# A transformer block with two attention layers and experts: expert sums moved to VectorE, 16-head low halves to GpSimd, every order of work rewritten

**Trace summary.** How to read it: one execution, slowest core, us unless ns; L and a number is a source line. 1 busy time by engine, 2 the same in 40 slices (tenths; PEclk the granted TensorE clock), 3 DMA queues, 4 the chain that set the end, 5 groups by cost and what they waited for, 6 DMA issues and landing times.

```text
span 138.9 us, 3947 instructions; the slowest of 8 cores (135.3 to 138.9 us)
## 1 busy us (share of the span) xinstructions
PE 119.1 (86%) x1485; PEld 90.5 (65%) x1485; DVE 96.2 (69%) x217; ACT 87.3 (63%) x185; POOL 94.5 (68%) x168
## 2 busy tenths in 40 slices
PE   6956386988999969798999999699999999999970
PEld 2223373777878658686868877488786767776740
DVE  0328688566877978677757879999786895585351
ACT  3308636586564888556375655585889689767930
POOL 8844484269999598889864278508647437887863
PEclk9999969999999999999999999999999999999996
DMA  3899799972210111820000061000000000010102
GB/s 103 195 256 272 216 282 290 345 232 114 67 56 0 50 63 11 237 99 0 0 0 5 0 172 59 0 0 9 0 0 0 5 2 5 0 38 0 33 5 66
DMA packets 6398, 11.41 MB, mean 82 GB/s; under 512 B 992, under 2 KB 2424, under 8 KB 6380
## 3 DMA queue, kind: packets, MB, share of 16 engines
q1 hardware_dynamic: 6380, 11.16, 27.5%
HBM read 10.70 MB, written 0.46 MB: 80 GB/s over the span
## 4 chain that ended last, share of the span: by engine, by line
PE 53%; DVE 14%; POOL 11%; DMA 8%; issue 6%; ACT 5%; POOLq 1%; SPq 1%; DVEq 0%
PE quad L338 21%; PE path_ps L338 17%; DMA ctf<-in_ctx_T 5%; PE quad L584 4%; POOL p_lo L1458 3%; DMA xres<-in_x 3%; POOL ln_rs L1447 3%; PE quad L460 2%; POOL ln_ve L1444 2%; PE quad L565 2%; POOL ln_sh L1450 2%; DVE mx L1249 2%; DVE linw_lo L1085 1%; DVE mx L1167 1%; ACT xn L825 1%
## 5 line engine op out<-in xcount | busy, mean ns | idle before, releaser
L1529 POOL TENSOR_TENSOR xres<-xres,lin 112x256 f32<-112x256 f32 x32 | 26.2, 824 | 10.9 <-ACT lin L921 9.5
L921 ACT ACTIVATE lin<-quad,cgS 112x256 f32<-112x256 f32 x32 | 13.2, 477 | 6.3 <-PE quad L338 4.4
L1444 POOL TENSOR_SCALAR ln_ve<-ln_mv 112x1 f32<-112x1 f32 x16 | 5.2, 326 | 15.6 <-DVE ln_mv L1142 15.0
L825 ACT ACTIVATE xn<-xres,ln_sh,ln_rs 112x255 f32<-112x255 f32 (+1 forms) x16 | 9.6, 598 | 4.9 <-POOL ln_sh L1450 4.8
L1458 POOL TENSOR_TENSOR p_lo<-pT,p_hi 125x896 f16<-125x896 f32 (+1 forms) x8 | 11.8, 1501 | 1.2 <-ACT p_hi L853 1.2
L338 PE MATMUL quad<-wexs_hi,xT_hi 128*112 128x512 f16 x32 | 12.4, 388 | 0.0
L338 PE MATMUL quad<-wexs_hi,xT_lo 128*112 128x512 f16 x32 | 12.1, 379 | 0.0
L338 PE MATMUL quad<-wexs_lo,xT_hi 128*112 128x512 f16 x32 | 12.1, 379 | 0.0
L1447 POOL TENSOR_TENSOR ln_rs<-ln_ve,cst 112x1 f32<-112x1 f32 x16 | 9.9, 617 | 3.0 <-DMA cst<-in_consts 0.5
L413 PE MATMUL path_ps<-cst,xn 112*128 112x112 f32 x32 | 6.3, 280 | 6.0 <-ACT xn L825 5.9
L1249 DVE TENSOR_REDUCE mx<-quad 112x8 f32<-112x896 f32 x8 | 8.6, 1088 | 2.8 <-PE quad L565 2.8
(11 more groups left out here) (208 smaller groups left out, 456.7 us busy)
## 6 DMA issues: line engine op xcount, KB each, us to landing
wex<-in_w_exp SPq DMA_DIRECT2D x4, 512.0 KB, 7.1
ctf<-in_ctx_T SPq DMA_DIRECT2D x4, 375.0 KB, 6.3
keys<-in_ctx_n SPq DMA_DIRECT2D x4, 375.0 KB
lin<-in_w_lin SPq DMA_DIRECT2D x5, 256.0 KB, 6.0
last_ex<-in_last_rows SPq DMA_DIRECT2D x4, 256.0 KB, 8.7
last<-in_last_rows SPq DMA_DIRECT2D x1, 516.0 KB, 6.3
wqk<-in_w_qk SPq DMA_DIRECT2D x1, 512.0 KB, 7.6
xres<-in_x SPq DMA_DIRECT2D x4, 112.0 KB, 6.3
```

Source lines behind the costliest of these rows:

```text
L825: act.activation(xn[b][:, 0:w], xres[:, b, 0:w], ACT.Identity, bias=ln_sh[b][:], scale=ln_rs[b][:])\
L921: act.activation(part[:, e, :], shared("EFHI"[j], b)[0:LQ, 0, n * D:(n + 1) * D], ACT.Identity, scale=cgS[b][:, e:e + 1]).then_inc(weighed ...
L1444: pool.tensor_scalar(ln_ve[b][:], ln_mv[b][:, 1:2], EPS, None, ALU.add).then_inc(path.sem(b), 1)
L1529: pool.tensor_tensor(xres[:, b], xres[:, b], part[:, e, :], ALU.add).then_inc(added.sem(b), 1)
```

**Old kernel.**

| what | value |
|---|---|
| median of 3 runs | 143.11 us (140.43 to 143.71) |
| the profiled execution, its own time | 140.63 us |
| its span on the slowest core | 138.9 us (cores: 135.3 to 138.9) |
| TensorE busy | 119.1 us, 86% |
| VectorE busy | 96.2 us, 69% |
| ScalarE busy | 87.3 us, 63% |
| GpSimd busy | 94.5 us, 68% |
| chain of waits, by engine | TensorE 53%, VectorE 14%, GpSimd 11%, DMA 8%, issue 6%, ScalarE 5% |

**Task.**

```python
x = x + tanh(g_xattn[0]) * L0_xattn(layernorm(x), ctx)         # 4 heads, bias bo
x = x + tanh(g_ffn[0])   * L0_ffn(layernorm(x))                # W plus a low-rank product, bias b
x = x + tanh(g_xattn[1]) * L1_xattn(layernorm(x), ctx, ctx)    # one head
x = x + tanh(g_ffn[1])   * L1_ffn(layernorm(x))
# x: (32, 112, 256), ctx: (32, 375, 192), float32; layernorm: (x - mean) / sqrt(var + 1e-5)

def L1_ffn(x):
    q, k, v = heads(x @ W_qkv + b_qkv)                         # 16 heads of 16
    attn_out = softmax(q @ k.T / sqrt(16)) @ v
    gate = softmax(x @ W_gate + b_gate)                        # 8 experts
    combine = gate, kept for the two largest, 0 elsewhere
    expert_out = einsum("bsd,edf->bsef", x, W_experts) + b_experts
    return attn_out + einsum("bsef,bse->bsf", expert_out, combine)
```

**Modification.** The expert sums leave ScalarE and GpSimd: VectorE reads each expert's product in PSUM, multiplies it by its weight and adds it to the residual rows in one instruction (combine_experts), and the expert's bank is released by that instruction. The subtraction that makes the low halves of the 16-head probabilities (probs2_lo) goes from VectorE to GpSimd, and the addition of eps in each layer norm from GpSimd to VectorE (row_stats, rstd). The first K projection begins with its high halves before the low halves are ready. Each batch element's transposed context has a buffer of its own (two of them in the buffer of the expert weights), so that its load waits for nothing; the first expert weights wait for those two instead. The memsets are merged over batch elements. The order of loads, the TURNS and the call lists of all engines are rewritten.

```diff
@@ -42,10 +42,10 @@
 
 
 TURNS = (
-    "k1 v0 b1 a1 v1 d1 b2 k3 b3 a3 c3 G0 F0 t0 t1 G1 E1 F1 E2 q2 E3 H3",
-    "k1 v0 b1 a1 v1 d1 b2 k3 b3 a3 c3 s0 t0 t1 q1 p0 G2 G3 q2 H2 F3 p3",
-    "k0 a0 b0 c0 d0 k2 c1 a2 v2 c2 d2 A0 d3 v3 s0 H0 s1 q0 q1 p0 t2 s2 p1 H1 I1 p2 s3 t3 q3 p3 I3",
-    "k0 a0 b0 c0 d0 k2 c1 a2 v2 c2 d2 A0 d3 v3 E0 s1 q0 I0 t2 s2 p1 F2 p2 s3 t3 q3 I2",
+    "k1 v0 a1 d0 v1 a2 b2 c2 d2 A0 E0 t1 G2 F1 G3 q2 E3 p3 I3",
+    "k1 v0 a1 d0 v1 a2 b2 c2 d2 A0 v3 G0 t0 s0 G1 t1 s1 q1 p0 H1 E2 q2 H2 F3 q3 p3 I2",
+    "k0 a0 b0 b1 c0 k2 c1 d1 v2 k3 b3 a3 d3 c3 v3 t0 s0 F0 q0 s1 q1 p0 t2 s2 p1 F2 s3 p2 t3 q3",
+    "k0 a0 b0 b1 c0 k2 c1 d1 v2 k3 b3 a3 d3 c3 H0 q0 I0 E1 t2 s2 p1 I1 s3 p2 t3 H3",
 )
 
 
...
@@ -144,7 +144,9 @@
         wex_hi, wex_lo = pair("wexs", [P, KD, E, D])
 
 
-        ctf, kvs = sb("ctf", [P, 2, KD, LK]), sb("kvs", [P, 2, LK], F16)
+        ctf01, kvs = sb("ctf01", [P, 2, KD, LK]), sb("kvs", [P, NB, LK], F16)
+        ctf = [ctf01[:, b] for b in range(2)] + [wex[:, b].rearrange("p k e n -> p (k e n)")[:, 0:KD * LK].rearrange(
...
@@ -234,14 +240,13 @@
         st2 = [chains(f"st2{g}", "ps exp hi lo") for g in range(2)]
         pv2 = chains("pv2", "ps recip norm")
         moe = chains("moe", "ps0 ps1 ps2 ps3")
-        weighed = chains("weighed", "e0 e1 e2 e3 e4 e5 e6 e7")
         added = chains("added", "e0 e1 e2 e3 e4 e5 e6 e7 o")
 
 
         released = {"k": (kps, "lo"), "v": (vps, "lo"), "a": (sh0[0], "max"), "b": (sh0[1], "max"), "c": (st0[0], "exp"),
                     "d": (st0[1], "exp"), "A": (A_s, "lo"), "G": (vg_s, "exp"), "s": (sh2[0], "max"), "t": (sh2[1], "max"),
-                    "p": (st2[0], "exp"), "q": (st2[1], "exp"), "E": (weighed, "e1"), "F": (weighed, "e3"),
-                    "H": (weighed, "e5"), "I": (weighed, "e7")}
+                    "p": (st2[0], "exp"), "q": (st2[1], "exp"), "E": (added, "e1"), "F": (added, "e3"),
+                    "H": (added, "e5"), "I": (added, "e7")}
         turns = [bank.split() for bank in TURNS]
 
...
             def load_ctx_T(b):
-
-                if b >= 2:
-                    sp.wait_ge(*ctT[0].after("lo", b - 2))
-                    sp.wait_ge(*ctT[1].after("lo", b - 2))
-                sp.dma_start(ctf[:, b % 2], ctx_T[b]).then_inc(ct_in.sem(b), DMA)
+                sp.dma_start(ctf[b], ctx_T[b]).then_inc(ct_in.sem(b), DMA)
...
             def load_experts(j):
 
-                if j >= 2:
+                if j < 2:
+                    sp.wait_ge(*ctT[0].after("lo", j + 2))
+                    sp.wait_ge(*ctT[1].after("lo", j + 2))
+                else:
                     sp.wait_ge(*wex_s[j - 2].after("lo"))
...
             load_x(0)
-            sp.dma_start(cst[:], consts).then_inc(ident_in, DMA)
-            sp.dma_start(lin[:, WV], w_lin[:, WV]).then_inc(wv_in, DMA)
+            load_wk()
+            load_lora()
+            load_ident()
             load_ctx_T(1)
-            sp.dma_start(lin[:, WQ], w_lin[:, WQ]).then_inc(wq_in, DMA)
-            load_x(1)
-            sp.dma_start(c16[:], consts16).then_inc(consts_in, DMA)
-            sp.dma_start(kr[:], k_rows).then_inc(consts_in, DMA)
-            sp.dma_start(gate_in[:], gates).then_inc(gates_in, DMA)
+            load_wq()
+            load_x(2)
+            load_wv()
+            load_gates()
+            load_blin()
             load_ctx_T(2)
-            load_x(2)
-            sp.dma_start(lin[:, WO], w_lin[:, WO]).then_inc(wo_in, DMA)
-            sp.dma_start(stack_f[:], b_lin).then_inc(blin_in, DMA)
+            load_wo()
+            load_x(3)
+            load_wf()
+            load_consts()
             load_ctx_T(3)
-            load_x(3)
-            for t, w in ((ldT, lora_downT), (dax, down_aux), (luT, lora_upT), (uaT, up_auxT)):
-                sp.dma_start(t[:], w).then_inc(lora_in, DMA)
-            sp.dma_start(lin[:, WF], w_lin[:, WF]).then_inc(wf_in, DMA)
-            sp.dma_start(last[:], last_rows[:, 0:NR]).then_inc(wf_in, DMA)
-            for t, w in ((l1q, w_l1qT), (l1k, w_l1kT), (l1r, last_l1q), (wv1, w_l1v)):
-                sp.dma_start(t[:], w).then_inc(layer1_in, DMA)
-            for t, w in ((wqk, w_qk), (wvg, w_vg)):
-                sp.dma_start(t[:], w).then_inc(ffn1_in, DMA)
             load_experts(0)
+            load_layer1()
+            load_ffn1()
             load_experts(1)
-            load_ctx_n(0)
             load_ctx_n(1)
             load_ctx_n(2)
+            load_ctx_n(0)
+            load_experts(2)
             load_ctx_n(3)
...
             def project_k(b):
-                pe.wait_ge(*wk_s.after("lo"))
-                pe.wait_ge(*ctT[0].after("lo", b))
-                pe.wait_ge(*ctT[1].after("lo", b))
+                pe.wait_ge(*wk_s.after("hi"))
+                pe.wait_ge(*ctT[0].after("hi", b))
                 take("k", b)
-                for m in range(KD):
-                    end = group(shared("k", b)[:, m, 0:LK], kv_terms(WK, slice(m * P, (m + 1) * P), slice(0, LK), b, True))
+                o = shared("k", b)
+                terms = [kv_terms(WK, slice(m * P, (m + 1) * P), slice(0, LK), b, True) for m in range(KD)]
+                for n in range(5):
+                    if n == 1:
+                        pe.wait_ge(*ctT[0].after("lo", b))
+                    if n == 2:
+                        pe.wait_ge(*wk_s.after("lo"))
+                    if n == 3:
+                        pe.wait_ge(*ctT[1].after("lo", b))
+                    for m in range(KD):
...
             warm_up()
             project_k(0)
+            lora_1()
             rows_T(0, 0)
+            rows_T(0, 1)
             project_k(1)
-            rows_T(0, 1)
             project_q(0)
+            lora_2()
             scores0(0, 0)
+            project_v(0)
+            scores0(1, 0)
             project_q(1)
             rows_T(0, 2)
-            project_v(0)
-            scores0(1, 0)
-            lora_1()
             max0_T(0)
+            scores0(1, 1)
+            lora_3()
+            scores0(0, 1)
             scores0_T(0, 0)
-            scores0(1, 1)
-            lora_2()
...
             experts(3, 1)
             scores2_T(1, 2)
-            values2(0)
-            scores2_T(0, 2)
+            experts(1, 2)
             experts(2, 2)
             scores2(0, 3)
             experts(0, 3)
+            scores2_T(0, 2)
+            values2(0)
             scores2(1, 3)
+            experts(1, 3)
+            max2_T(3)
             values2(1)
-            max2_T(3)
-            experts(1, 3)
             scores2_T(1, 3)
             experts(2, 3)
-            experts(3, 2)
             scores2_T(0, 3)
             values2(2)
             experts(3, 3)
...
                 act.wait_ge(*ct_in.after("c", b))
-                if b >= 2:
-                    act.wait_ge(*ctT[1].after("lo", b - 2))
-                act.activation(kvs[HD0:P, b % 2], ctf[HD0:P, b % 2, 1, :], ACT.Copy, scale=SX).then_inc(ctT[1].sem(b), 1)
...
-            def weigh_experts(j, b):
-                act.wait_ge(*moe.after(f"ps{j}", b))
-                act.wait_ge(*gate_s.after("scaled", b))
-                for n in range(2):
-                    e = 2 * j + n
-                    if b:
-
-                        act.wait_ge(*added.after(f"e{e}", b - 1))
-                    act.activation(part[:, e, :], shared("EFHI"[j], b)[0:LQ, 0, n * D:(n + 1) * D], ACT.Identity,
-                                   scale=cgS[b][:, e:e + 1]).then_inc(weighed.sem(b), 1)
-
             ctxT_hi(0)
             wk_hi()
-            ctxT_hi(1)
+            normalise(0, 1)
+            keys_hi(0)
             normalise(0, 0)
             wq_hi()
+            ctxT_hi(1)
+            lora_t1()
+            xT_hi(0, 1)
+            xT_hi(0, 0)
+            tanh_gates()
             wv_hi()
-            keys_hi(0)
-            xT_hi(0, 0)
-            ctxT_hi(2)
-            normalise(0, 1)
             keys_hi(1)
-            xT_hi(0, 1)
-            tanh_gates()
...
@@ -1140,11 +1161,14 @@
                 dve.wait_ge(*path.after(f"n{n}.stats", b))
                 dve.nop(nofuse=True)
                 dve.bn_aggr(ln_mv[b][:], ln_st[b][:]).then_inc(path.sem(b), 1)
+                dve.wait_ge(*path.after(f"n{n}.mv", b))
+                ts(ln_ve[b][:], ln_mv[b][:, 1:2], EPS, None, ALU.add).then_inc(path.sem(b), 1)
+
...
-            def probs2_lo(g, b):
-                dve.wait_ge(*st2[g].after("hi", b))
-
-                dve.wait_ge(*(pv0.after("ps", b + 2) if b < 2 else pv2.after("ps", b - 2)))
-                tt(p2(p_lo, b)[:, 2 * g:2 * g + 2, :, 0:LQ].rearrange("p n i q -> p (n i) q"),
-                   p2T(b)[:, 2 * g:2 * g + 2].rearrange("p n i q -> p (n i) q"),
-                   p2(p_hi, b)[:, 2 * g:2 * g + 2, :, 0:LQ].rearrange("p n i q -> p (n i) q"), ALU.subtract).then_inc(st2[g].sem(b), 1)
+            def combine_experts(j, b):
+                dve.wait_ge(*moe.after(f"ps{j}", b))
```

(280 more changed lines are left out.)

275 lines of the change are left out of this document (129 added, 146 removed).

**Outcome.** The edit saved 3.5% of the run time.

The changed kernel takes 136.34 us (median of 10 runs) against 143.41 us (median of 10 runs of the kernel before). The ratio of the two kernels is 0.9653, 95% interval 0.9585 to 0.9721; on another chip, beside the experiments, it was 0.9592 (0.9483 to 0.9701). The ratios leave out runs in which one die was held at a lower clock, which the medians contain, so that 0.9653 is not the quotient of the medians (0.951); two of the experiments had too few others for a ratio, and for these the stretches of their traces speak. The two executions whose traces are compared here took 140.63 and 135.94 us: they are 4.7 us apart, where the medians are 7.1 apart.

The account below looks back on a forecast made before the run. TensorE was taken to bound the kernel over most of its length. Gains of 2.5, 1 and 1 us against 0.5 us of new waits made -4 us from 143.1: 139.0 us forecast, between 135.0 and 143.5.

Parts of the forecast that it names:

- the start: At the kernel's start, normalising first, beginning the K projection on high halves and wait-free later context loads would gain 2.5 us.
- the shorter norm handoff in the middle: In the middle, where GpSimd passes eps to itself, a shorter handoff of the norm would gain 1 us.
- the end: At the kernel's tail, ScalarE and one GpSimd addition would drop out, gaining 1 us.
- new waits for expert banks: In the last stage, TensorE would wait 0.5 us for expert banks that VectorE releases later.
- The strongest way to the other side: From 76 to 116 us, VectorE releases expert banks last: 6.4 us of waits, about 146 us; chance of slower 0.15.

**Why the sum was right and its parts were not.**

The forecast was 139.0 us, a gain of 4 us: 2.5 from the start, 1 from the shorter norm handoff in the middle, 1 from the end, less 0.5 of new waits for expert banks. The time came to 136.34 us, inside the range of 135.0 to 143.5, and on the side forecast. By the medians the gain is 7.1 us, by the ratio of 0.9653 it is 5.0, and the two traced executions differ by 5.3 in the mean span of their cores: 0.6 from the start, 2.7 from the middle, 2.1 from the last layer, nothing from the end. That the sum came near was luck in part: errors of both signs met in it.

**The main cause is TensorE's shorter wait for the norm in the middle of the kernel.** From the first matmul of the attention product layer1_A to the last group of the first feed-forward layer the kernel before took 27.53 us on every core and the changed one 24.85. Before, on a core at full clock, GpSimd was busy 23.34 of 27.5 us and half of the chain of waits lay on it. With the addition of eps put back on GpSimd alone, the stretch took 26.39 us: 1.5 of the 2.7 us hang on that one small instruction, which had stood in a nearly full list. The forecast priced this term at 1 us from the handoff and did not ask how full GpSimd's list was: this is the mis-sized step. The mean spans of the cores on one chip step the same way: 138.65 us for the kernel before, 136.96 with the start alone changed, 134.45 with start and middle changed, so that the middle is the largest of these steps too. The rest of its 2.7 us, about 1.1, had no term; it is put down to the order of the lists, which was not tested by itself. The move pays only with the new lists: with eps alone moved in the kernel before, GpSimd began its subtractions just ahead of a VectorE instruction that then stood still behind them, and the stretch grew to 30.37 us.

**The last layer won 2.1 us where the forecast booked a loss of 0.5.** The step said that TensorE, busy nearly throughout, had only 1.6 us of idle time there and would get new waits from a VectorE 89% busy. VectorE came to 49.36 of 58.8 us, 84%, and 32 sums to 15.3 us, as forecast (15.5); but no wait of TensorE for an expert bank is listed on any core, and its idle time fell from 1.8 to 0.4 us on a core at full clock. With the last layer alone put back as it was, it took 60.50 instead of 59.15 us. So 1.4 us are shown to come from the moves and their lists together. The rest of the 2.1 is not shown to be theirs: the old last layer took 61.20 us in the trace of the kernel before, with two cores at a granted clock of 0.97 there, but 60.20 us in the trace with the start alone changed, whose last layer is the same code. The two moves hang together: with only the sums returned to ScalarE and GpSimd the kernel took 149.91 us, as 24.5 us of additions met 14.9 us of low halves on GpSimd. The other half, only the low halves returned to VectorE, wasn't tried.

**By the traces, the start won less than its term.** The step named the right waits: TensorE's two idle times before the first normalised rows, 1.73 and 2.71 us, became one of 0.52 us. But by the mean over the cores layer1_A began only 0.6 us earlier (44.42 against 44.99). TensorE's idle time up to there fell by 2.5 us (from 9.0 to 6.5), as much as the forecast counted; but its busy time on the same 415 matmuls rose by 2.0 us (from 36.0 to 37.9). The clock goes with it: from 8 to 16 us the granted clock lay between 0.58 and 0.88 on the eight cores of the changed kernel and between 0.79 and 1.00 before; from 16 to 26 us it was 0.81 to 1.00 and 0.83 to 1.00. Summed as (1 - granted clock) x length over these two stretches, that is 3.0 us a core against 1.3, an estimate of 1.7 us that the clock took back from what the lists had won. The forecast had no term for it. How large the start's share of the time is stays open: 0.6 us by these two traces; 1.1 us by a trace with the start alone undone, which also lengthened the middle by 1.3 us; 1.7 us by the mean span of the cores with the start alone changed; and more by the ratio of that kernel to the one before, which goes by the slowest core: 0.9748 (0.9645 to 0.9851), or 3.6 us of 143.41. The slowest cores, which the first profile shows, suggest 2.0 us (46.49 and 44.49), but the cores of a single run differ by 2.6 us or more at that point.

**The end won nothing.** From the last matmul to the end of the span it is 3.80 us in both kernels: ScalarE's weighing lay beside the last value products, which still end on VectorE, one GpSimd addition and the store in both. The forecast took the last expert for the last work, though a value product comes behind it.

**The strongest way to the other side did not happen in the form described.** It had VectorE, nearly full, release the expert banks late, for 6.4 us of waits. None of these appeared. One long wait did appear on the slowest core, 2.2 us behind late expert weights in ScalarE's list; that core has no gain in the last layer (61.00 us against a mean of 61.20 before).

**What to carry to other kernels.**

Price an instruction by how full its engine's list is in the stretch, and not by its own duration: here 0.33 us of eps for each norm, on a GpSimd that was busy for 85% of the stretch, was worth 1.5 us to a TensorE that seemed to wait for ScalarE and VectorE. Such a move shifts what overlaps with what, so it has to be timed with the lists it will run in: with the old lists it cost 2.8 us. Cut the traces of all cores at points where both kernels have done the same work before giving the gain to a part; the slowest core alone put the start at 2.0 us where the mean has 0.6. Two moves that swap load between two engines are one change: with the sums alone put back, the kernel became 5% slower than the one before.

**What the runs showed of the hardware.**

An instruction of VectorE with two inputs in SBUF can stand still for as long as GpSimd reads. With eps alone moved in the kernel before, GpSimd's two subtractions began at 46.46 us, one right behind the other, and VectorE's split of weights at 46.51 us: it took 3.37 us, where the same instruction took 0.68 us in the kernel before. The Trainium skill ("SBUF — State Buffer", "Who interferes with whom") states that such an instruction contends with a GpSimd instruction that reads SBUF, that the ports they share are an exclusive lock, and that the order of issue decides which one is blocked. By that rule the split, issued second, ends only behind the subtractions; this trace agrees, 49.88 against 49.33 us.

TensorE's clock falls to half (1.2 GHz) in both kernels, and for longer with the new start. On the slowest core of the changed kernel TensorE was busy for 0.86 us from 9 to 10 us, at a granted clock of 1.00, and throughout from 10 to 11 us, at 0.65; from 11 to 16 us it was granted 0.50. Over the eight cores the granted clock from 8 to 16 us was 0.84 to 0.92 on average in the three traces with the old start and 0.69 to 0.82 in the six with the new one. In the run with eps alone moved it fell behind a pause: TensorE was busy 0.02 of 3 us from 47 to 50 us, and was granted 0.69 from 50 to 54 us.
